# Rotary table spread by TensorE, one stacked selection and an earlier zeroing of V's tile in an attention and expert layer on eight cores

**Trace summary.** How to read it: one execution, slowest core, us unless ns; L and a number is a source line. 1 busy time by engine, 2 the same in 40 slices (tenths; PEclk the granted TensorE clock), 3 DMA queues, 4 the chain that set the end, 5 groups by cost and what they waited for, 6 DMA issues and landing times.

```text
span 82.0 us, 1647 instructions; the slowest of 8 cores (81.3 to 82.0 us)
## 1 busy us (share of the span) xinstructions
PE 75.3 (92%) x548; PEld 58.1 (71%) x548; DVE 65.9 (80%) x154; ACT 46.5 (57%) x101; POOL 45.8 (56%) x55
## 2 busy tenths in 40 slices
PE   4976999989899999999999879999999999999970
PEld 1333658779677777776875446668899999999960
DVE  5739999998989799999999968769997878387520
ACT  1992647987988888979795582550254222134200
POOL 7648314998999999999999799100086000000000
PEclk9999999999999999999999999999999999999999
DMA  0989992000003546545466000000000000001001
GB/s 10 211 217 260 303 313 117 0 0 0 0 8 43 150 167 176 142 92 150 157 176 162 14 8 0 0 0 0 0 0 8 0 0 0 0 0 64 0 0 64
DMA packets 3607, 6.17 MB, mean 75 GB/s; under 512 B 656, under 2 KB 1808, under 8 KB 3600
## 3 DMA queue, kind: packets, MB, share of 16 engines
q1 hardware_dynamic: 3312, 5.82, 25.4%
q10 hardware_dynamic: 288, 0.26, 1.3%
HBM read 5.82 MB, written 0.26 MB: 74 GB/s over the span
## 4 chain that ended last, share of the span: by engine, by line
PE 62%; DVE 25%; DMA 4%; issue 4%; POOL 1%; DVEq 0%; POOLq 0%
PE s_bank L388 10%; PE stk_bank L388 10%; DVE mpl L777 9%; PE pv_bank L366 9%; PE st_bank L351 9%; PE s_bank L327 7%; PE pv_bank L435 5%; PE aux L435 5%; DMA xt<-in_x_dram 4%; DVE kM L769 4%; PE st_bank L425 3%; DVE xn L726 2%; PE stk_bank L315 1%; PE stk_bank L306 1%; PE stk_bank L337 1%
## 5 line engine op out<-in xcount | busy, mean ns | idle before, releaser
L613 ACT ACTIVATE probs<-st_bank 128x512 f32<-128x512 f32 x32 | 18.8, 595 | 6.4 <-PE st_bank L351 6.2
L777 DVE TENSOR_REDUCE mpl<-s_bank 128x2 fp32r<-128x512 f32 x32 | 21.1, 685 | 1.7 <-PE s_bank L327 1.0
L327 PE MATMUL s_bank<-kM,qS 128*128 128x256 f32 x64 | 13.6, 300 | 0.7 <-DVE mpl L777 0.5
L351 PE MATMUL st_bank<-qM,kM 128*128 128x256 f32 x64 | 14.1, 307 | 0.1
L999 POOL TENSOR_TENSOR wup_lo<-w_raw,wup_hi 128x704 fp32r<-128x704 f32 (+1 forms) x8 | 13.7, 1711 | 0.7
L351 PEld LDWEIGHTS st_bank<-qM,kM 128*128 128x128 f32 x64 | 9.6, 188 | 5.4 <-issue 3.8
L327 PEld LDWEIGHTS s_bank<-kM,qS 128*128 128x128 f32 x64 | 9.6, 189 | 2.0 <-issue 1.7
L366 PE MATMUL pv_bank<-probs,vE 128*32 128x256 f32 x128 | 10.0, 390 | 0.0
L972 POOL TENSOR_SCALAR veps<-mv 128x1 f32<-128x1 f32 x4 | 0.9, 225 | 12.7 <-DVE mv L808 8.2
L260 PE MATMUL s_bank<-zeros_b 128*128 128x512 bf16 x18 | 6.4, 491 | 1.2 <-DVE zeros_b L880 1.2
L638 ACT ACTIVATE hT_hi<-st_bank 128x512 fp32r<-128x512 f32 (+1 forms) x6 | 3.4, 564 | 7.0 <-PE st_bank L425 6.9
(11 more groups left out here) (123 smaller groups left out, 176.8 us busy)
## 6 DMA issues: line engine op xcount, KB each, us to landing
w_raw<-in_w_up_dram SPq DMA_DIRECT2D x6, 352.0 KB, 3.3
w_raw<-in_w_down_dram SPq DMA_DIRECT2D x4, 352.0 KB, 3.2
w_raw<-in_w_up_dram SPq DMA_DIRECT2D x2, 356.0 KB, 7.1
cst<-in_table_c_dram SPq DMA_DIRECT2D x1, 324.0 KB, 6.1
tab<-in_table_a_dram SPq DMA_DIRECT2D x1, 258.5 KB, 5.5
xt<-in_x_dram SPq DMA_DIRECT2D x2, 128.0 KB, 5.3
out_dram<-res SPq DMA_DIRECT2D x2, 128.0 KB, 1.7
ct<-in_ctx_dram ACTq DMA_DIRECT2D x1, 128.0 KB, 3.8
```

Source lines behind the costliest of these rows:

```text
L327: mm = pe.matmul(s_bank[h % 2][:, t * T:(t + 1) * T], qS[:, n % KBUF, t * P:(t + 1) * P], kM[:, n % KBUF, h, :], start=True, stop=True)
L351: mm = pe.matmul(st_bank[h % 2][:, s * T:(s + 1) * T], kM[:, n % KBUF, h, s * P:(s + 1) * P], qM[:, n % 2, :], start=True, stop=True)
L613: nc.scalar.activation(probs[:, n % 2, h, :, :].rearrange("p s t -> p (s t)"), st_bank[h % 2][:], ACT.Exp, scale=SCALE).then_inc(exp_done, 1)
L777: nc.vector.tensor_reduce(mpl[:, n % 2, :, Q * h + MROW], s_bank[h % 2][:].rearrange("p (t s) -> p t s", t=TC), AX.X, ALU.max, negate=True ...
```

**Old kernel.**

- time, median of 3 runs: 85.24 us (85.21 to 85.35)
- the profiled execution's own time: 85.28 us
- its span on the slowest core (81.3 to 82.0 us over the cores): 82.0 us
- busy: PE / DVE / ACT / POOL: 75.2 / 65.9 / 46.4 / 45.8 us
- granted TensorE clock, mean per core: 0.997 to 1.000
- chain that ended last, over the whole span: PE 62%, DVE 23%, DMA 7%
- loads: table with biases / constants with selections: 258.5 KB / 324 KB
- the same, from issue to landing: 6.2 us / 6.5 us

**Task.**

```python
# x: (32, 64, 256), ctx: (32, 64, 256); 8 heads of 8 channels; 8 experts of 176 hidden units
def xattn(x, c):
    q, k, v = split_heads(proj(x, Wq, bq)), split_heads(proj(c, Wk, bk)), split_heads(proj(c, Wv, bv))
    q = q * cos(q_emb) + rotate_half(q) * sin(q_emb)
    k = k * cos(k_emb) + rotate_half(k) * sin(k_emb)
    p = softmax(einsum('bhtc,bhsc->bhts', q, k) / sqrt(8))
    return proj(merge_heads(einsum('bhts,bhsc->bhtc', p, v)), Wo, bo)

def ffn(x):                                   # rows of 256
    top_s, top_i = top_k(x @ Wg.T, 2)
    w = scatter(softmax(top_s), top_i)        # weight of each expert
    return sum_e(w[e] * ((silu(x @ W1[e].T) * (x @ W2[e].T)) @ W3[e].T))

x = x + tanh(g_xattn) * xattn(layernorm(x), ctx)
x = x + tanh(g_ffn) * ffn(layernorm(x))
```

**Modification.** The cosine and sine table no longer comes as 128 rows of fp32. It comes as 24 rows of bf16 (eight different rows, each value as a sum of three bf16 terms) beside a 24 x 128 selection, and one matmul spreads it over 128 partitions into a PSUM bank; ScalarE copies it to `tab`. The biases move into the load of the projection weights. The selection for stacking is loaded by itself (256 KB) and rounded by one ScalarE copy; its four groups share a tile, and each stacking matmul uses the 32 rows of its own group instead of all 128 with zeros elsewhere. GpSimd no longer zeroes `sel_r`, and zeroes V's tile `vE` ahead of `inverse_root(0)` instead of behind it. On TensorE five warm matmuls, the spread and two more warm ones replace eight warm ones, and K's projection of pair 1 stands where three warm matmuls stood between `stack_k(0)` and `stack_q(0)`.

```diff
-A_COS, A_SIN, A_BIAS = 0, T, 2 * T
-A_ALL = A_BIAS + 5
-
-C_SEL, C_ID = 0, 4 * P
+TERMS = 3
+R_ROWS = TERMS * KCH
+R_TAB, R_SEL = 0, 2 * T
+R_ALL = R_SEL + P
+
+BIAS = 8
+C_ID = 0
...
 def rope_tables():
+
+
     inv = np.float32(1.0) / np.power(np.float32(10000.0), np.arange(0, KCH, 2, dtype=np.float32) / np.float32(KCH))
     f = np.arange(T, dtype=np.float32)[:, None] * inv.astype(np.float32)[None, :]
     f = np.concatenate([f, f], axis=-1)
     sign = np.where(np.arange(KCH) < KCH // 2, -1.0, 1.0).astype(np.float32)
-    cos = np.tile(np.cos(f).T, (P // KCH, 1))
-    sin = np.tile((np.sin(f) * sign).T, (P // KCH, 1))
-    return np.concatenate([cos, sin], axis=1).astype(np.float32)
-
-
-def constants():
-    out = np.zeros((P, C_ALL), np.float32)
+    rest = np.concatenate([np.cos(f).T, (np.sin(f) * sign).T], axis=1).astype(np.float32)
+    out = np.zeros((TERMS, KCH, R_ALL), np.float32)
+    for k in range(TERMS):
+        term = (rest.view(np.uint32) & np.uint32(0xFFFF0000)).view(np.float32)
+        out[k, :, R_TAB:R_TAB + 2 * T] = term
+        rest = rest - term
+        out[k, :, R_SEL:R_SEL + P] = np.arange(P)[None, :] % KCH == np.arange(KCH)[:, None]
+    return (out.reshape(R_ROWS, R_ALL).view(np.uint32) >> np.uint32(16)).astype(np.uint16)
+
+
+def selections():
...
-        wp = sb("wp", [P, 5, P])
+        wp_all = sb("wp_all", [P, BIAS + 5 * P])
+        wp = wp_all[:, BIAS:].rearrange("p (n c) -> p n c", n=5)
+        bias = [wp_all[:, i:i + 1] for i in range(5)]
         wo = sb("wo", [P, C + 1])
-        tab = sb("tab", [P, A_ALL])
-        cosT, sinT = tab[:, A_COS:A_COS + T], tab[:, A_SIN:A_SIN + T]
-        bias = [tab[:, A_BIAS + i:A_BIAS + i + 1] for i in range(5)]
+        rope8 = sb("rope8", [P, R_ALL], BF16)
+        tab = sb("tab", [P, 2 * T])
+        cosT, sinT = tab[:, 0:T], tab[:, T:2 * T]
...
-        sel_r = sb("sel_r", [P, 4, GPP, P], F32R)
+        sel, sel_r = sb("sel", [P, 4, P]), sb("sel_r", [P, 4, P], F32R)
...
-        WARM_START, WARM_Q, WARM_STACK, WARM_FIRST = 8, 1, 3, 1
+        WARM_START, WARM_TABLE, WARM_Q, WARM_STACK, WARM_FIRST = 5, 2, 1, 3, 1
...
+        WP_Q, WP_V = BIAS + 2 * P, BIAS + 4 * P
 
         @block.sync
         def _(sp):
             sp.dma_start(xt[:, 0, :], x_d[0]).then_inc(x_in[0], 16)
-            sp.dma_start(wp[:, 0:2, :], w_proj[:, 0:2, :]).then_inc(wp_in[0], 16)
-            sp.dma_start(tab[:], table_a).then_inc(tab_in, 16)
+            sp.dma_start(wp_all[:, 0:WP_Q], w_proj[:, 0:WP_Q]).then_inc(wp_in[0], 16)
+            sp.dma_start(sel[:], table_s).then_inc(sel_in, 16)
+            sp.dma_start(ct[:, 1, :], c_d[1]).then_inc(c_in[1], 16)
             sp.dma_start(cst[:], table_c).then_inc(cst_in, 16)
-            sp.dma_start(ct[:, 1, :], c_d[1]).then_inc(c_in[1], 16)
             sp.dma_start(xt[:, 1, :], x_d[1]).then_inc(x_in[1], 16)
-            sp.dma_start(wp[:, 4, :], w_proj[:, 4, :]).then_inc(wp_in[2], 16)
+            sp.dma_start(wp_all[:, WP_V:], w_proj[:, WP_V:]).then_inc(wp_in[2], 16)
             sp.dma_start(gts[:], gates.to_broadcast([P, 2])).then_inc(small_in, 16)
...
+            def spread_table():
+
+                pe.wait_ge(rope_in, 16)
+                pe.matmul(pv_bank[:, 0:2 * T], rope8[0:R_ROWS, R_SEL:R_SEL + P], rope8[0:R_ROWS, R_TAB:R_TAB + 2 * T],
+                          start=True, stop=True).then_inc(table_spread, 1)
...
+                if p == 0:
+                    pe.wait_ge(table_ready, 1)
...
             def stack_k(n):
                 p, g = n // GPP, n % GPP
+                rows = slice(g * GH * KCH, (g + 1) * GH * KCH)
                 pe.wait_ge(rope[p], ROPE if p else ROPE - 1)
-                if n < GPP:
-                    pe.wait_ge(sel_ready, g + 1)
+                if n == 0:
+                    pe.wait_ge(sel_ready, 1)
                 if n == 1:
                     pe.wait_ge(k_masked, HP)
                 if n >= 1:
@@ -303,16 +330,17 @@
                         if n == 0:
                             warm(WARM_STACK)
                         pe.wait_ge(k_rest, 1)
-                    mm = pe.matmul(k_stack(n), sel_r[:, 2 + part, g, :], src[:, p, 0, :],
+                    mm = pe.matmul(k_stack(n), sel_r[rows, 2 + part, :], src[rows, p, 0, :],
                                    start=(part == 0), stop=(part == 1))
                 mm.then_inc(k_stacked, 1)
 
             def stack_q(n):
 
                 p, g = n // GPP, n % GPP
+                rows = slice(g * GH * KCH, (g + 1) * GH * KCH)
                 for part, src in enumerate((kq_hi, kq_lo)):
                     pe.wait_ge(rope[p], 2 * ROPE if p else 2 * ROPE - 2 + part)
-                    mm = pe.matmul(stk_bank[n % 2][:, 0:T], sel_r[:, part, g, :], src[:, p, 1, :],
+                    mm = pe.matmul(stk_bank[n % 2][:, 0:T], sel_r[rows, part, :], src[rows, p, 1, :],
                                    start=(part == 0), stop=(part == 1), skip_group_check=True)
...
             warm(WARM_START)
+            spread_table()
+            warm(WARM_TABLE)
             pe.wait_ge(wp_in[0], 16)
             project_k(0, st_bank[0])
             warm(WARM_Q)
@@ -447,9 +477,8 @@
                 project_q(0, st_bank[1], r)
             warm(WARM_STACK)
             stack_k(0)
-            warm(WARM_STACK)
+            project_k(1, aux)
             stack_q(0)
-            project_k(1, aux)
             score(0, 0)
             score(0, 1)
             stack_k(1)
...
-            def copy_sel(g):
-                rows = slice(g * GH * KCH, (g + 1) * GH * KCH)
-                nc.scalar.activation(sel_r[rows, :, g, :], cst[rows, C_SEL:C_SEL + 4 * P].rearrange("p (a c) -> p a c", a=4),
-                                     ACT.Identity).then_inc(sel_ready, 1)
-
             def copy_rope(i):
 
                 act.wait_ge((k_proj, q_proj)[i], 4)
...
             act.dma_start(ct[:, 0, :], c_d[0]).then_inc(c_in[0], 16)
-            act.dma_start(wp[:, 2:4, :], w_proj[:, 2:4, :]).then_inc(wp_in[1], 16)
+            act.dma_start(rope8[0:R_ROWS, :], table_r.bitcast(BF16)).then_inc(rope_in, 16)
+            act.dma_start(wp_all[:, WP_Q:WP_V], w_proj[:, WP_Q:WP_V]).then_inc(wp_in[1], 16)
             act.wait_ge(pool_consts, 1)
             nc.scalar.activation(table_loaded[:], powers[:], ACT.Exp)
 
+            act.wait_ge(table_spread, 1)
+            nc.scalar.activation(tab[:], pv_bank[:, 0:2 * T], ACT.Identity).then_inc(table_ready, 1)
             act.wait_ge(k_zeroed, KBUF)
             for j in range(GH):
                 rows = slice(Q * j, Q * j + Q)
+                if j == GH - 1:
+                    act.wait_ge(sel_in, 16)
+                    nc.scalar.activation(sel_r[:], sel[:], ACT.Identity).then_inc(sel_ready, 1)
                 last = nc.scalar.activation(kM[rows, :, j, :], kM[rows, :, (j + 1) % GH, :].bitcast(F32), ACT.Identity, bias=1.0)
             last.then_inc(k_ones, 1)
-            act.wait_ge(cst_in, 16)
-            act.wait_ge(sel_zeroed, 1)
-            for g in range(2):
-                copy_sel(g)
             act.wait_ge(k_ones, 1)
...
-            for g in range(2, GPP):
-                copy_sel(g)
             copy_rope(1)
...
             norm_x(0)
-            dve.wait_ge(tab_in, 16)
+            dve.wait_ge(table_ready, 1)
             rotate()
...
             nc.gpsimd.memset(powers[:], -0.5).then_inc(pool_consts, 1)
             nc.gpsimd.memset(kM[:, KBUF - 1].bitcast(F32), 0.0).then_inc(k_zeroed, 1)
-            nc.gpsimd.memset(sel_r[:].bitcast(F32), 0.0).then_inc(sel_zeroed, 1)
+            nc.gpsimd.memset(vE[:], 0.0).then_inc(v_zeroed, 1)
             pool.wait_ge(pool_consts, 1)
             inverse_root(0, ln1, root1, mv, veps, rstd)
-            nc.gpsimd.memset(vE[:], 0.0).then_inc(v_zeroed, 1)
 
             pool.wait_ge(rope[0], 4)
             nc.gpsimd.tensor_tensor(kq_lo[:, 0, 0, :], rot_a[:, 0, 0, :], kq_hi[:, 0, 0, :].bitcast(F32),
@@ -1021,7 +1044,7 @@
             for i in range(SLOTS):
                 last = nc.gpsimd.memset(pairs[:, :, i, :, SLOTS * KCH + i], 1.0)
             last.then_inc(v_ones, 1)
-            pool.wait_ge(tab_in, 16)
+            pool.wait_ge(table_ready, 1)
...
-    biases = _np.stack([_np.concatenate([v, v]) for v in (bk, bk[swap], bq, bq[swap], bo)], axis=1)
-    table_a = _np.concatenate([rope_tables(), biases], axis=1)
+    biases = _np.zeros((P, BIAS), wq.dtype)
+    for i, v in enumerate((bk, bk[swap], bq, bq[swap], bo)):
+        biases[:, i] = _np.concatenate([v, v])
+    w_proj = _np.concatenate([biases, w_proj.reshape(P, 5 * P)], axis=1)
```

More of the change, by code:

```diff
@@ L95, in constants @@
                     sel[:, j, c, kind, Q * j + r * KCH + c] = 1.0
-    out[:, C_SEL:C_SEL + 4 * P] = sel.reshape(P, 4 * P)
+    return sel.reshape(P, 4, P)
+def constants():
+    out = np.zeros((P, C_ALL), np.float32)
     out[:, C_ID:C_ID + P] = np.eye(P, dtype=np.float32)
@@ L99, in constants, with build @@
     return out
```

(16 more changed lines are left out.)

**Outcome.** The kernel now needs 5.0% more time.

The changed kernel took 89.56 us (median of 9 runs, 89.34 to 90.02), the kernel before 85.41 us beside it (10 runs). The ratio is 1.050, with a 95% interval of 1.046 to 1.054: 4.2 us slower. The profiled execution took 90.16 us; its cores span 86.6 to 88.0 us.

A forecast was written before the change was run, and what follows sets the result against it. Where the change acts, the kernel was taken to wait for the table's load until 7.79 us, then K's projection bounds. First product 0.6 to 1.15 us sooner, 0.85 taken, nothing later: 84.4 us, range 83.8 to 85.2.

The forecast's parts named there:

- should arrive at the end almost whole: VectorE's chain into the groups: it runs with hardly a gap, so the start's gain, taken as 0.85 us, reaches the end.
- nothing more later: Everything after the first product: no further gain or loss counted beyond the start's 0.85 us.
- The table near 5 us, the first product at 6.65 to 7.25 us: Start: table ready near 5 us; VectorE's first product moves from 7.81 to 6.65 to 7.25, gaining 0.6 to 1.15 us.
- Q's projection follows K's at once: TensorE at the start: x ready about 1.3 us sooner, so Q's projection follows directly and VectorE is free for K.
- Normalising x 1.3 us sooner, with the zeroing of V's tile moved ahead: Start: normalising took 1.86 us beside GpSimd's zeroing, 0.54 for pair 1; zeroing earlier makes x ready about 1.3 us sooner.
- ScalarE's added copies bring no loss: ScalarE at the start: table and selection copies end near 9 us, just before the stacked K needs it; little slack.
- The strongest way to the other side: Start: late table load, TensorE idle, then slow through K's and Q's projections; about 0.9 us for Q, time 85.6 us.

**Why the prediction was wrong.**

It forecast 84.4 us (83.8 to 85.2) and the kernel took 89.56. The failure is in the main not in the start, which the prediction was about, but in what it left at nothing: it said that the gain "should arrive at the end almost whole" and took "nothing more later" for the rest of the change. That is the step that failed. Three costs stood there: 2.5 us, 0.9 us and about 0.8 us.

**Main cause: stacking over 32 rows, 2.5 of the 4.2 us.** The prediction gave this part of the change no term. The selection matmuls used only the 32 rows of their group instead of all 128 with zeros elsewhere. Used alone in the kernel before, stacking matmuls of 32 rows took it from 85.59 to 87.86 us, 2.9% (2.5 to 3.4%). With 128 rows put back, the changed kernel took the time of before by the ratio (0.999, 0.993 to 1.005; its median over ten runs is 0.5 us higher). The traces show where: a group's period grew from 4.14 to 4.49 us. A run of four 32-row matmuls between 128-row ones has 0.18 us more on the way in and 0.19 more on the way out; the 32-row matmul itself is no faster, 0.12 us from start to start like one of 128. TensorE bounds the groups (79% of the chain), so each gap reaches the end. The Trainium skill states this in "TensorEngine Tiling (Array Packing)", Key Properties: "Changing tiling mode (not just tile) drains the TensorE." The trace agrees, with 0.35 us a group.

**Second cause: a stretch at half the clock, 0.9 us here.** On 57 of 88 core records of the changed kernel the mean granted clock was 0.978 to 0.981, and every run had such a core. In the profiled execution this is a fall to 0.5 (1.2 GHz of 2.4) for about 3.5 us, between 14.5 and 21 us. It became common through the 32 rows together with the swap, which put pair 1's K projection in place of three warm matmuls. Both put into the kernel before gave 89.38 us (ratio 1.051) and a fallen clock on 19 of 32 core records, the 32 rows alone 1.029 and none. With the swap taken out of the changed kernel none of 32 fell, and the ratio went from 1.050 to 1.039, which is the 0.9 us. With 128 rows the changed kernel, swap and all, showed no core at 0.98 in 18 runs (in one of them the four cores of a die had 0.935 to 0.972). The prediction named the swap nowhere. Why the clock answers to both is not shown, and the two are not strictly needed: with nine warm matmuls at the start one core fell at 8.4 us, after a wait of 1.38 us and before any 32-row matmul, and seven of 216 core records of the kernel before have a mean clock of 0.98. "TensorE: Matmul & The Clock Gate" of the Trainium skill (Part 1) says that the clock is set by how busy the array has lately been. The traces agree in part: without the swap TensorE was busy 2.00 of the 2 us in which it was busy 1.44 with it, but behind the same wait of 0.56 us five cores of one execution fell and three didn't.

**The rest, about 0.8 us: the new start.** Without the swap the changed kernel still has a ratio of 1.039 (1.033 to 1.046) where the 32 rows alone have 1.029 (1.025 to 1.034). What is left between them is the new loads, the table's matmul and the moved zeroing. The late table, the late Q weights and the slow pace below would account for it, but no run took them out one by one, and the intervals just touch, so this share is argued and not shown.

**The table near 5 us, the first product at 6.65 to 7.25 us.** Mis-sized. The table's matmul began at 3.8 to 4.2 us on seven cores and at 5.35 on the slowest, because the 30 KB load stood behind 128 KB of context; put ahead of it, it began at 3.42 on all eight, but then K's projection waited for the context on seven. The first product came at 7.19 to 7.63 us, and at 8.74 on the slowest core, against 7.19 to 7.88 before. There was also less to win than the chain suggests: in the kernel before VectorE waited for the table for 0.27 to 0.55 us on five cores, and on three not at all.

**Q's projection follows K's at once.** The prediction expected this because x would be ready sooner. Wrong. Its weights had moved to the third place in their stream, and on seven of the eight cores TensorE's weight load waited 0.8 to 1.3 us for them, to 7.6 to 8.3 us. On several cores Q also ran at the slow pace, up to 2.07 us instead of 1.10. Q's first product came at 9.03 to 10.79 us instead of 8.75 to 9.44, and the gain at K was given back there.

**Normalising x 1.3 us sooner, with the zeroing of V's tile moved ahead.** Right: normalising took 0.41 us instead of 1.86, from 5.40 us in both kernels on most cores, behind the same wait for the root. It moved nothing while Q's weights and TensorE were later.

**ScalarE's added copies bring no loss.** Right: the rounded selection was ready at 8.1 to 9.7 us over the eight cores, and the first stacking matmul began at 9.5 to 11.3 us.

**The strongest way to the other side.** This was described as the late table, the idle TensorE and its slow pace, for 85.6 us. It happened, on the slowest cores, and with 128-row stacking it cancelled the gain (ratio 0.999). With 128 rows and the gap closed by nine warm matmuls ahead of the table's matmul the changed kernel took 84.79 us, ratio 0.993 (0.986 to 0.999), with the first product at 6.81 to 7.47 us. So the start's gain exists, at 0.6 us, once the 32 rows and the gap are away; the two ratios overlap at their edges, so what the gap costs is not firmly measured.

**What to carry to other kernels.**

Where TensorE bounds a loop, count each passage between matmuls of different row counts as a cost of its own (0.18 to 0.19 us here), and set zero rows in the weights against it: using fewer rows saved no time in a matmul of the same width. Take warm matmuls out only with the granted clock of all cores in view, since a fall on some cores is paid by every run. Look at what stands ahead of a small load that others wait for: here 30 KB behind 128 KB in one stream came up to 2.4 us later than ahead of them. Put first, it pushed the large load back, so look at what waits for that one too.

**What the runs showed of the hardware that was not expected.**

- A passage from 128-row to 32-row matmuls cost 0.18 us and the one back 0.19, each spread over two intervals between starts; a group with one of each took 0.35 us longer.
- The granted clock fell to 0.5 for about 3.5 us in a stretch where TensorE had hardly a gap: with 32-row stackings and a wait of 0.56 us a few us earlier, on 14 of 24 profiled cores in three kernels. With 128-row stackings the same wait went with no fall on 24 of 24.
- A granted clock of 1.00 in the records doesn't mean full pace. At the start of the profiled executions warm matmuls of 512 columns are 0.43 us apart at a granted clock of 1.00, and 0.25 later (three in a chain piece of 0.75 us). With a gap at the start and 32-row stackings one profiled core stayed slow until about 23 us and spanned 92.3 us, at a mean clock of 1.00.
- The matmul that waits for a load of 24 rows and 30 KB began at 3.42 us with the load first in its stream, and at 3.64 to 5.82 us, by the core, with 128 KB ahead of it.
